# Up projections of a routed feed-forward layer with the weights stationary instead of the tokens

### What is the reference?

```python
E, TOPK, D, F = 8, 2, 128, 512
weights, selected_experts = jax.lax.top_k(gate_logits, TOPK)   # weights then softmax
sorted_hidden = jnp.take(rep, sort_idx, axis=0)                # rows sorted by expert
layer_1 = _gmm(sorted_hidden, w0, onehot)                      # (rows, 128) x (128, 512) of the row's expert
layer_2 = _gmm(sorted_hidden, w1, onehot)
intermediate = jax.nn.silu(layer_1) * layer_2                  # (rows, 512)
layer_3 = _gmm(intermediate, wo, onehot)                       # (rows, 512) x (512, 128)
```

### What does the change do?

The up projections swap their operands: for each of the four blocks of 128 columns of w0 (and of w1), the weight block is the stationary operand and the transposed tile x_t (128 columns) the moving one. The results come out with the features on the partitions, as `y` needs them, so that `it` and its two copies `it_out` and `it_half` are gone. The stationary blocks come from `w_now`, a buffer of two parities in a part of `rep` that is free in this stage: for each tile VectorE copies the expert's w0 (128x512) into it and ScalarE its w1, each after it has read the number of the expert into a register of its own. The two banks that held the transposed blocks now give `x_ps` and `y_ps` a second buffer.

```diff
--- before.py
+++ after.py
@@ -171,7 +171,10 @@
         assert taken[0] <= 2 * GH * P_W
         taken[0] = 0
         x_tile, x_t = part(2, D), part(2, P)
-        silu_sb, inter, inter_t = part(2, F), part(2, F), part(2, F)
+
+        w_now = rep[:, 3 * E * F * 2:3 * E * F * 2 + 2 * TOP * F * 2].bitcast(F32)\
+            .rearrange("p (s w f) -> p s w f", s=2, w=TOP)
+        silu_sb, inter = part(2, F), part(2, F)
         y_sb = part(2, D)
         assert taken[0] <= 2 * GH * P_W
         rank = sb("rank", [P, E])
@@ -224,7 +227,7 @@
         late_ps = s_ps[1][:, 0, 0:NT * E].rearrange("p (t e) -> p t e", e=E)
         count_ps = s_ps[3][:, 0, 0:E]
         slot_sums = s_ps[2][:, 0, 0:2 * MAX_TILES].rearrange("p (s n) -> p s n", s=2)
-        x_ps, y_ps = s_ps[0][:, 0, 0:P], s_ps[1][:, 0, 0:D]
+        x_ps, y_ps = [s_ps[0][:, 0, 0:P], pv[:, 0:P]], [s_ps[1][:, 0, 0:D], misc[:, 0:D]]
 
 
         s_const_made = sem("const_made")
@@ -301,15 +304,14 @@
         s_slots_known = sem("slots_known")
         s_experts_in = sem("experts_in")
         s_tile_in = [sem(f"tile_in{i}") for i in range(2)]
+        s_w0_now = sem("w0_now")
+        s_w1_now = sem("w1_now")
         s_x_mm = sem("x_mm")
         s_xt_out = sem("xt_out")
         s_l1_mm = sem("l1_mm")
         s_silu_ffn = sem("silu_ffn")
         s_l2_mm = sem("l2_mm")
         s_gu_out = sem("gu_out")
-        s_it_mm = sem("it_mm")
-        s_it_out = sem("it_out")
-        s_it_half = sem("it_half")
         s_y_mm = sem("y_mm")
         s_y_out = sem("y_out")
         s_y_stored = [sem(f"y_stored{i}") for i in range(2)]
@@ -705,34 +707,39 @@
             def x_out(j, par):
                 act.wait_ge(s_x_mm, j + 1)
                 act.wait_ge(s_l2_mm, met(j - 1))
-                act.copy(x_t[:, par, :], x_ps).then_inc(s_xt_out, 1)
+                act.copy(x_t[:, par, :], x_ps[par]).then_inc(s_xt_out, 1)
 
             def silu(j, par):
                 act.wait_ge(s_l1_mm, j + 1)
                 act.wait_ge(s_gu_out, met(j - 1))
                 act.activation(silu_sb[:, par, :], l1_ps[par], ACT.Silu).then_inc(s_silu_ffn, 1)
 
-            def it_half(j, par):
-                act.wait_ge(s_it_mm, j + 1)
-                act.wait_ge(s_y_mm, met(j - 1))
-                act.copy(inter_t[:, par, F // 2:F], pv[:, 0:F // 2]).then_inc(s_it_half, 1)
-
             def y_out(j, par, stored):
                 act.wait_ge(s_y_mm, j + 1)
                 act.wait_ge(s_y_stored[par], stored * 16)
-                act.copy(y_sb[:, par, :], y_ps).then_inc(s_y_out, 1)
-
+                act.copy(y_sb[:, par, :], y_ps[par]).then_inc(s_y_out, 1)
+
+            def w1_copy(j, par):
+                e = act.value_load(expert_i[0:1, bass.ds(j, 1)], min_val=0, max_val=E - 1)
+                act.wait_ge(s_l2_mm, met(j - 1))
+                act.copy(w_now[:, par, 1, :], w1_sb[:, bass.ds(e * F, F)]).then_inc(s_w1_now, 1)
+
+            act.wait_ge(s_experts_in, 3 * 16)
+            act.wait_ge(s_routed, 1)
+            w1_copy(0, 0)
+            w1_copy(1, 1)
             x_out(0, 0)
             silu(0, 0)
             x_out(1, 1)
 
             def two_tiles(i, last=False):
                 silu(2 * i + 1, 1)
-                it_half(2 * i, 0)
+                w1_copy(2 * i + 2, 0)
                 x_out(2 * i + 2, 0)
                 y_out(2 * i, 0, i)
                 silu(2 * i + 2, 0)
-                it_half(2 * i + 1, 1)
+                if not last:
+                    w1_copy(2 * i + 3, 1)
                 if not last:
                     x_out(2 * i + 3, 1)
                 y_out(2 * i + 1, 1, i)
@@ -741,7 +748,6 @@
             with act.Fori(1, MAX_TILES // 2 - 1) as i:
                 two_tiles(i)
             two_tiles(MAX_TILES // 2 - 1, last=True)
-            it_half(MAX_TILES - 1, 0)
             y_out(MAX_TILES - 1, 0, MAX_TILES // 2)
 
 
@@ -1032,6 +1038,11 @@
             link(dve.reciprocal(top_w[:, 0, :], gap[:, :]))
             dve.tensor_tensor(top_w[:, 1, :], gap_exp[:, :], top_w[:, 0, :], ALU.mult).then_inc(s_top_weights, 1)
 
+            dve.wait_ge(s_routed, 1)
+            first_expert = dve.value_load(expert_i[0:1, 0:1], min_val=0, max_val=E - 1)
+            dve.wait_ge(s_experts_in, 3 * 16)
+            dve.tensor_copy(w_now[:, 0, 0, :], w0_sb[:, bass.ds(first_expert * F, F)]).then_inc(s_w0_now, 1)
+
             dve.wait_ge(s_slot_mm, 1)
             link(dve.tensor_reduce(slot_no[:, :], slot_sums.rearrange("p s n -> p n s"), AX_X, ALU.add))
             link(dve.tensor_scalar(second[:, :], slot_no[:, :], float(TOKENS), -float(TOKENS), ALU.is_gt, ALU.mult))
@@ -1045,27 +1056,31 @@
             def gate_up(j, par):
                 dve.wait_ge(s_l2_mm, j + 1)
                 dve.wait_ge(s_silu_ffn, j + 1)
-                dve.wait_ge(s_it_mm, met(j - 1))
+                dve.wait_ge(s_y_mm, met(j - 1))
                 dve.tensor_tensor(inter[:, par, :], l2_ps[par], silu_sb[:, par, :], ALU.mult)\
                     .then_inc(s_gu_out, 1)
 
-            def it_out(j, par):
-                dve.wait_ge(s_it_mm, j + 1)
-                dve.wait_ge(s_y_mm, met(j - 1))
-                dve.tensor_copy(inter_t[:, par, 0:F // 2], misc[:, 0:F // 2]).then_inc(s_it_out, 1)
-
+            def w0_copy(j, par):
+                e = dve.value_load(expert_i[0:1, bass.ds(j, 1)], min_val=0, max_val=E - 1)
+                dve.wait_ge(s_l1_mm, met(j - 1))
+                dve.tensor_copy(w_now[:, par, 0, :], w0_sb[:, bass.ds(e * F, F)]).then_inc(s_w0_now, 1)
+
+            w0_copy(1, 1)
             gate_up(0, 0)
-
-            def two_tiles(i):
-                it_out(2 * i, 0)
+            w0_copy(2, 0)
+
+            def two_tiles(i, last=False):
                 gate_up(2 * i + 1, 1)
-                it_out(2 * i + 1, 1)
+                if not last:
+                    w0_copy(2 * i + 3, 1)
                 gate_up(2 * i + 2, 0)
+                if not last:
+                    w0_copy(2 * i + 4, 0)
 
             two_tiles(0)
-            with dve.Fori(1, MAX_TILES // 2) as i:
+            with dve.Fori(1, MAX_TILES // 2 - 1) as i:
                 two_tiles(i)
-            it_out(MAX_TILES - 1, 0)
+            two_tiles(MAX_TILES // 2 - 1, last=True)
 
 
             def gated_sum(b):
@@ -1290,8 +1305,8 @@
 
             def x_tr(j, par):
                 pe.wait_ge(s_tile_in[par], met(tile_count(j, par)))
-                pe.wait_ge(s_xt_out, met(j))
-                pe.transpose(x_ps, x_tile[:, par, :], ident[:, :]).then_inc(s_x_mm, 1)
+                pe.wait_ge(s_xt_out, met(j - 1))
+                pe.transpose(x_ps[par], x_tile[:, par, :], ident[:, :]).then_inc(s_x_mm, 1)
 
             def tile_count(j, par):
                 return (j - par) // 2 * 16 + 16 if isinstance(j, int) else (j - par) * 8 + 16
@@ -1299,32 +1314,29 @@
             def expert(j):
                 return pe.value_load(expert_i[0:1, bass.ds(j, 1)], min_val=0, max_val=E - 1)
 
-            def l1(j, par, e):
+            def wide(dst, w, j, par):
+
+                for c in range(FC):
+                    ins = pe.matmul(dst[:, c * P:(c + 1) * P], w_now[:, par, w, c * P:(c + 1) * P], x_t[:, par, :],
+                                    start=True, stop=True)
+                return ins
+
+            def l1(j, par):
+                pe.wait_ge(s_w0_now, j + 1)
                 pe.wait_ge(s_xt_out, j + 1)
                 pe.wait_ge(s_silu_ffn, met(j - 1))
-                pe.matmul(l1_ps[par], x_t[:, par, :], w0_sb[:, bass.ds(e * F, F)], start=True, stop=True)\
-                    .then_inc(s_l1_mm, 1)
-
-            def l2(j, par, e):
+                wide(l1_ps[par], 0, j, par).then_inc(s_l1_mm, 1)
+
+            def l2(j, par):
+                pe.wait_ge(s_w1_now, j + 1)
                 pe.wait_ge(s_gu_out, met(j - 1))
-                pe.matmul(l2_ps[par], x_t[:, par, :], w1_sb[:, bass.ds(e * F, F)], start=True, stop=True)\
-                    .then_inc(s_l2_mm, 1)
-
-            def it(j, par):
+                wide(l2_ps[par], 1, j, par).then_inc(s_l2_mm, 1)
+
+            def y(j, par, e):
                 pe.wait_ge(s_gu_out, j + 1)
-                pe.wait_ge(s_it_out, met(j))
-                pe.wait_ge(s_it_half, met(j))
+                pe.wait_ge(s_y_out, met(j - 1))
                 for c in range(FC):
-                    half, at = (misc, pv)[c * 2 // FC], c % (FC // 2) * P
-                    ins = pe.transpose(half[:, at:at + P], inter[:, par, c * P:(c + 1) * P], ident[:, :])
-                ins.then_inc(s_it_mm, 1)
-
-            def y(j, par, e):
-                pe.wait_ge(s_it_out, j + 1)
-                pe.wait_ge(s_it_half, j + 1)
-                pe.wait_ge(s_y_out, met(j))
-                for c in range(FC):
-                    ins = pe.matmul(y_ps, inter_t[:, par, c * P:(c + 1) * P],
+                    ins = pe.matmul(y_ps[par], inter[:, par, c * P:(c + 1) * P],
```

(10 more changed lines are left out.)

### Where does the old version spend its time?

How to read it: one execution, slowest core, us unless ns; L and a number is a source line. 1 busy time by engine, 2 the same in 40 slices (tenths; PEclk the granted TensorE clock), 3 DMA queues, 4 the chain that set the end, 5 groups by cost and what they waited for, 6 DMA issues and landing times. The chain is left out here.

```text
span 732.6 us, 15377 instructions
## 1 busy us (share of the span) xinstructions
PE 624.7 (85%) x4356; PEld 352.3 (48%) x4357; DVE 436.2 (60%) x1721; ACT 352.7 (48%) x820; POOL 276.6 (38%) x391
## 2 busy tenths in 40 slices
PE   2368999999989999999999944699999999999910
PEld 1124445455454445455455433366666666666610
DVE  5376778879786798797778457233333333333337
ACT  1005566666665666566566612244444444444432
POOL 4232232334322333243202010365565565665525
PEclk9999999999998999999999965899999999999965
DMA  7635225052340430604300019011111111111166
GB/s 247 173 69 128 49 63 128 3 121 72 74 119 5 93 97 24 153 17 101 91 3 2 17 24 331 22 45 39 43 39 39 39 41 42 39 39 43 32 183 173
DMA packets 38396, 56.11 MB, mean 77 GB/s; under 512 B 6984, under 2 KB 30536, under 8 KB 37056
## 3 DMA queue, kind: packets, MB, share of 16 engines
q1 hardware_dynamic: 33792, 46.05, 23.9%
q0 software_dynamic: 4544, 9.32, 4.2%
HBM read 39.79 MB, written 15.16 MB: 75 GB/s over the span
## 5 line engine op out<-in xcount | busy, mean ns | idle before, releaser
L912 DVE CUSTOM_DVE_ANT_0 masked_s<-s_ps,mask_s 128x256 bf16<-128x256 f32 (+3 forms) x512 | 227.5, 487 | 80.2 <-PE s_ps L1137 76.0
L657 ACT ACTIVATE work<-t_ps 128x512 f32<-128x512 f32 (+2 forms) x384 | 197.8, 529 | 134.2 <-PE t_ps L1153 133.5
L1151 PE MATMUL t_ps<-rep 75*128 75x256 bf16 (+3 forms) x512 | 146.1, 311 | 13.0 <-DMA rep<-max_t 3.8
L1137 PE MATMUL s_ps<-rep 72*128 72x256 bf16 (+3 forms) x512 | 138.6, 317 | 14.2 <-issue 11.6
L1153 PE MATMUL t_ps<-mask_t,ident_b 128*128 128x128 bf16 x512 | 104.7, 223 | 0.0
L594 POOL DMA_INDIRECT work<-h_scr,token_i x71 | 68.8, 969 | 94.1 <-PE s_ps L1294 68.1
L1055 DVE COPY work<-misc_ps 128x256 f32<-128x256 f32 x71 | 30.1, 424 | 121.4 <-PE pv_ps L1319 121.4
L1151 PEld LDWEIGHTS t_ps<-rep 75*128 75x128 bf16 x512 | 49.5, 99 | 100.0 <-ACT work L657 69.6
L1165 PE MATMUL pv_ps<-work,v_aug 128*9 128x512 f32 (+3 forms) x1024 | 94.8, 445 | 0.0
L601 POOL DMA_INDIRECT y_scr<-work,pair_i x71 | 70.0, 986 | 31.2 <-ACT work L723 29.1
L1327 PEld LDWEIGHTS s_ps<-rep,work 128*128 128x128 f32 x568 | 68.9, 191 | 22.3 <-issue 22.3
(11 more groups left out here) (174 smaller groups left out, 773.4 us busy)
## 6 DMA issues: line engine op xcount, KB each, us to landing
rep<-q_scr SPq DMA_DIRECT2D x21, 384.0 KB
rep<-k_scr SPq DMA_DIRECT2D x7, 1152.0 KB
rep<-in_L_ffn_w SPq DMA_DIRECT2D x2, 2048.0 KB, 12.3
rep<-y_scr SPq DMA_DIRECT2D x16, 256.0 KB, 5.1
q_scr<-split_area SPq DMA_DIRECT2D x24, 128.0 KB, 2.4
k_scr<-split_area SPq DMA_DIRECT2D x24, 128.0 KB, 7.9
mod_rows<-mod_scr SPq DMA_DIRECT2D x1, 2944.0 KB, 9.2
h_scr<-h SPq DMA_DIRECT2D x8, 256.0 KB, 2.4
```

Source lines behind the costliest of these rows:

```text
L657: act.activation(probs[:, slot, heads[0]:heads[-1] + 1, KT_AT[kt]:KT_AT[kt] + KT_W[kt]], t_ps[u % T_BANKS][:, 0, 0:len(heads) * KT_W[kt]] ...
L912: ins = dve.tensor_tensor_reduce(masked_s[:, u % S_BANKS, i * w:(i + 1) * w], s_ps[u % S_BANKS][:, 0, i * w:(i + 1) * w], mask_s[:, SEQ - ...
L1137: ins = pe.matmul(at, q_rep[par][0:PROD, hd, qt * P:(qt + 1) * P], k_rep[par][0:PROD, hd, 0:w], start=True, stop=True)
L1151: pe.matmul(at, k_rep[par][0:ROWS, hd, kt * P:(kt + 1) * P], q_rep[par][0:ROWS, hd, kt * P:SEQ], start=True, stop=True)
```

### What were the times without the change?

| | |
|---|---|
| median of 3 runs | 727.32 us (725.73 to 732.67) |
| profiled execution | 734.51 us, span 732.6 us |
| TensorE busy, whole span | 624.7 us, 85% |
| VectorE, ScalarE, GpSimd busy | 60%, 48%, 38% |
| TensorE share of the chain that ended last | 32%, nearly all in lines of the experts' stage |
| mean granted clock of the profiled run | 0.944 |

### Faster or slower?

The edit saved 4.2% of the run time.

The changed kernel takes 698.4 us (median; 696.03 to 701.6) beside 729.08 us for the kernel before in the same comparison: ratio 0.9581, 95% interval 0.9513 to 0.965. That is 30.7 us less.

A forecast was written before the change was run, and what follows sets the result against it. The prediction took TensorE's stream as the bound: per tile 0.92 + 0.92 + 0.11 + 0.92 = 2.87 us instead of 3.19, over 71 tiles 22.7 us off 727.3. It forecast 705 us, between 696 and 717.

The forecast's parts named there:

- TensorE sets the pace: In the stage of the experts TensorE is busy 39.72 of 40 us, so the distance between its starts counts.
- The transposes' 0.44 us a tile come off: In TensorE's stream, the four transposes of each tile take 0.44 us, which the change removes.
- l1 and l2 in eight passes cost 0.06 more each, 0.12 a tile: On TensorE, each up projection as eight 128-column passes with weight loads costs 0.92 us, like y, instead of 0.86.
- A tile lasts 3.19 us before: On TensorE before the change, one tile read from the timeline runs from 561.09 to 564.28, 3.19 us.
- The sum of 0.32 a tile, 22.7 us, 705 us: TensorE's tile falls to 2.87 us, 0.32 less; over 71 tiles 22.7 us, so 727.3 becomes 704.6 us.
- The copies for the first tiles hide behind the routing and the first gather: At the start of the experts' stage, the first weight copies should mostly hide behind those waits; no size given.
- ScalarE's loop is 2.66 us, just under TensorE's, with the read of the expert's number hidden under silu: ScalarE's order per tile: 1.06 to silu, silu 0.60, weight copy 0.60, x_out about 0.40; 2.66 against 2.87 us.
- The way to a slower kernel, 0.9 us in ScalarE's loop: If the expert-number read doesn't hide and adds 0.9 us on ScalarE, a tile takes 3.56 us, the kernel about 753.

### Why was the prediction right, and which of its terms were off?

The change took 729.08 to 698.4 us. The main cause of the gain is that four transposes per tile left TensorE's stream, which was full before and after. With them put back on the changed kernel, read by nobody, the time was 727.56 us beside 728.76 for the kernel before; with them and their copies taken out of the kernel before, so that y multiplies blocks that are not transposed, it was 690.55 us.

The means from one tile to the next, each worked out from the same 66 distances between the starts of x_tr (the transpose of a tile's rows), divide the change into its parts:

| kernel | us per tile | step |
|---|---|---|
| before | 3.238 | |
| its copies of the transposed blocks and y's wait for them out | 3.161 | -0.077 |
| its transposes out too | 2.722 | -0.439 |
| the new form, no weight copies (every tile by expert 0's weights) | 2.789 | +0.067 |
| the weight copies (the changed kernel) | 2.818 | +0.029 |

The step to the new form also holds the second buffers, which gave nothing when tried alone, and a fixed address of the weights in place of one from a register, which was not tried alone.

- **TensorE sets the pace.** This held in the main: 40.00 of 40 us busy after, 39.72 before, at the granted clock of 1.00, the level of 2.4 GHz. After the change ScalarE's loop is as long or longer by 0.06 us in every second tile.
- **The transposes' 0.44 us a tile come off.** This held: 0.439 between the two kernels without the copies, one with and one without the transposes.
- **l1 and l2 in eight passes cost 0.06 more each, 0.12 a tile.** Mis-sized: together they cost 0.067. The 0.92 was the distance of one y to the next l1 in the kernel before, where it varies from 0.89 to 0.93 outside the long tiles. Without the copies of the transposed blocks and y's wait for them it is 0.89 or 0.90 in every tile, so 0.92 was not the price of eight passes alone. Eight passes take 0.89, beside 0.86 for two of 512 columns.
- **A tile lasts 3.19 us before.** This one tile was not the mean. Most take 3.16 to 3.20, but every sixth 3.56 or more, 3.238 on average. One turn of TensorE's loop holds six tiles, and y waited for the copies of the transposed blocks, which ended 0.23 us ahead of its first load at the turn; so, as the timeline reads, the sequencer could not run ahead over the turn. In the tile behind it they ended 0.16 us ahead and l1 came without a gap, so the wait costs only where a turn follows. With the copies and that wait removed from the kernel before, all tiles took 3.15 to 3.17 us and the kernel 723.68 instead of 729.87 us; some 0.063 of the 0.077 us a tile is the eleven long tiles. The change removes the same wait. That the extra lies at the turn is read from its period; the turn alone was not moved.
- **The sum of 0.32 a tile, 22.7 us, 705 us.** Measured 0.420 a tile and 698.4 us, inside the range of 696 to 717. Two missed terms lie on the same side, 0.077 for the copies and the wait before the turn and 0.05 too much for the form; the 0.029 of the weight copies, put at nothing, lies on the other. From the first x_tr to the last the stage is 28.1 us shorter (227.7 to 199.6), as the first tiles gain nothing. About 1.5 us more came at the end of the stage: from the last tile's l1 to the end of the last y it is 3.99 us (661.69 to 665.68) after and 5.54 before, where the last transposes and copies stood in a row. Together that is 29.7 of the 30.7 us.
- **The copies for the first tiles hide behind the routing and the first gather.** This held: TensorE was idle for 4.95 us before the first x_tr, and for 4.99 before the change. The first two distances are 0.47 us longer in sum (4.67 and 3.31 beside 4.54 and 2.97).
- **ScalarE's loop is 2.66 us, just under TensorE's, with the read of the expert's number hidden under silu.** The loop (l1, silu, the read, the copy of w1, the copy of the next tile's transposed rows called x_out, the next l1) was the right thing to fear, and both its size and the hidden read were wrong: it takes 2.79 and 2.85 us. From start to start, silu follows l1's first product after 1.09 to 1.15 instead of 1.06, the copy follows silu after 0.72 or 0.80 instead of 0.60, x_out follows the copy after 0.52 or 0.53 instead of 0.60, and l1 comes 0.37 to 0.45 later, as assumed (0.40). In the kernel before, the instruction behind silu followed it after 0.51 (562.15 to 562.66); so the read does not hide, and by this difference costs 0.21 to 0.29 us there. It was not taken out by itself, but behind a copy without a read the next copy starts after 0.52 us. All the weight copies with their reads cost the kernel 0.029 us a tile: with none of them, every tile using expert 0's weights, it took 695.25 us. That a loop 0.13 to 0.19 us longer than forecast cost so little is luck: TensorE's stream takes 2.789 us by itself and hides all but 0.06 of it, in every second tile. With the w1 copy doubled the kernel took 734.98 us, more than the 729.87 of the kernel before.
- **The way to a slower kernel, 0.9 us in ScalarE's loop.** It did not happen, but the doubled copy shows that the mechanism is real: 0.52 us more on ScalarE made the tile 0.510 us longer.
- **The two new buffers** played no part: with one buffer each the kernel took 696.44 us and 2.818 us a tile.

The Trainium skill, "Perfetto Trace Analysis", section "Identifying the Most-Contended Engine", judges TensorE's headroom by the arithmetic done against the peak and by the busy share of its weight loads, instead of the busy share of its products. For the weight loads the traces here do not agree: they were busy for 26.08 of 40 us before, and yet the transposes, which take 0.44 us from start to start, shortened the tile by 0.439 when they went. After the change they are busy for 40.00 of 40, and the kernel is faster. The share of the peak was not worked out here. With float32 moving blocks of 512 columns it was the distance between starts that told the pace.

### What carries over to other kernels?

Where one engine's stream is full, count a tile by the distance between its starts, as a mean over a whole turn of the loop and not from one tile; then take out the operations that only rearrange data, here by choosing which operand is stationary. Add up the loop of every engine that takes over work, from its input to the moment at which the full engine goes on: ScalarE was 59% busy (23.59 of 40 us) and had no slack left, as its copy of w1 sat in front of the copy that TensorE waited for. A wait that ends late, just ahead of a loop's turn, can cost the turn as well.

### What did the runs show that was not expected?

- In 11 tiles of the kernel before, one for each turn of TensorE's loop, there were about 0.4 us more, and none in any kernel whose y waits for the product alone, with or without transposes and with or without register addresses in l1 and l2.
- Two passes of 512 float32 columns take 0.86 us from start to start, eight of 128 take 0.89: taking each block of 128 weight columns as a stationary operand of its own, in place of one moving operand of 512 columns, costs 4%.
- VectorE copies 128x512 float32 from SBUF to SBUF in 0.46 us on average (0.43 and 0.51 stand in the timeline), and ScalarE in 0.62. The gathers of GpSimd took 1.010 us beside the weight copies and 0.968 without them; with ScalarE's copy doubled they stayed at 1.009, so VectorE's copy is what is left to lengthen them. The Trainium skill, "SBUF — State Buffer", section "Who interferes with whom", says that a VectorE copy within SBUF can take the port pair that GpSimd uses and hold it for its whole length. The direction agrees, and the mean delay is 0.042 us; GpSimd was idle for 28.2 us before the 57 gathers counted, so there was room for it.
